# Feed-forward stage of a gated cross-attention block: the turns of the next batch ahead of the adapters' way down, the two output halves back to back

### Which function is being tuned?

```python
x = x + tanh(g_xattn[0]) * xattn(layernorm(x), ctx, ctx, Wq, bq, Wk, bk, Wv, bv, Wo, bo)
x = x + tanh(g_ffn[0]) * ffn(layernorm(x), weight, bias, lora_A, lora_B, starts)

def ffn(x, ...):
    y = einsum('bsd,od->bso', x, weight) + bias
    lo = einsum('bsr,bor->bso', einsum('bsd,brd->bsr', x, A[adapter]), Bw[adapter])
    return y + where(use_lora, lo, 0)
```

### Which lines change?

TensorE's turns of batch i + 1 stood between the two output halves of batch i; they now stand ahead of `lora_down(i)`, and the output halves follow each other with nothing between. The programs of the other engines, all waits, buffers and instructions are the same.

```diff
     def feed_forward(i):
+        turn_x2(i + 1)
         lora_down(i)
         feed(i, 0)
-        turn_x2(i + 1)
         feed(i, 1)
```

### What did one profiled run look like?

One profiled execution on the slowest core, in us unless ns is written; L12 is line 12 of the kernel. 1 busy time (PEld: TensorE's weight loads), 2 busy tenths in 40 slices (PEclk: granted clock), 3 DMA queues, 4 the chain that ended last, 5 costly groups with the idle time before them and its releaser, 6 DMA issues.

```text
span 1706.5 us, 33876 instructions
## 1 busy us (share of the span) xinstructions
PE 1670.8 (98%) x11140; PEld 1433.5 (84%) x11140; DVE 946.0 (55%) x1901; ACT 710.9 (42%) x2627; POOL 503.3 (29%) x408
## 2 busy tenths in 40 slices
PE   6899999999999999999999999999999999999999
PEld 5899999999999877777777777777668888888887
DVE  7554444444443466666666666666654444444442
ACT  4122222222222677777777777777621111111110
POOL 4231113111311455555555555555420000000000
PEclk9999999999999999999999999999999999999999
DMA  7755665566556865655555555556532222222221
GB/s 262 235 184 161 205 199 172 160 188 214 164 172 167 266 153 155 156 161 161 149 147 147 147 147 150 156 155 155 157 123 75 74 74 74 74 74 74 74 78 45
DMA packets 155492, 251.08 MB, mean 147 GB/s; under 512 B 18145, under 2 KB 106081, under 8 KB 155458
## 3 DMA queue, kind: packets, MB, share of 16 engines
q1 hardware_dynamic: 155458, 250.63, 50.2%
HBM read 170.86 MB, written 79.72 MB: 147 GB/s over the span
## 4 chain that ended last, share of the span: by engine, by line
PE 94%; DVE 3%; DMA 2%; ACT 1%; issue 0%; SPq 0%; POOL 0%; ACTq 0%; DVEq 0%
PE bank L585 30%; PE bank L644 21%; PE bank L707 21%; PE bank L609 7%; PE bank L598 6%; PE bank L625 4%; PE bank L691 2%; PE bank L678 2%; PE bank L714 1%; PE bank L713 1%; DMA queries<-q_ring_lo 1%; DVE wide_lo L893 0%; ACT probs L812 0%; DMA raw_x<-in_x_t 0%; DMA cT_raw<-in_ctx 0%
## 5 line engine op out<-in xcount | busy, mean ns | idle before, releaser
L812 ACT ACTIVATE probs<-bank,neg_max 128x128 f32<-128x128 f32 x1024 | 362.8, 367 | 190.5 <-DVE neg_max L1041 190.3
L1277 POOL TENSOR_TENSOR probs<-probs,inv_sum 128x512 f32<-128x512 f32 x256 | 266.5, 1041 | 354.6 <-DVE inv_sum L1047 354.6
L585 PE MATMUL bank<-xT_hi,wide_hi 128*128 128x256 f32 x1024 | 293.0, 286 | 7.9 <-DVE q_ring_lo L933 4.3
L585 PE MATMUL bank<-xT_hi,wide_lo 128*128 128x256 f32 x1024 | 291.5, 285 | 0.0
L585 PE MATMUL bank<-xT_lo,wide_hi 128*128 128x256 f32 x1024 | 291.4, 285 | 0.0
L1038 DVE TENSOR_REDUCE row_max<-bank 128x4 f32<-128x512 f32 x256 | 175.7, 686 | 94.4 <-PE bank L598 94.4
L812 ACT ACTIVATION_READ_ACCUMULATOR probs<-bank,neg_max 128x1 f32 x1024 | 208.0, 203 | 0.0
L585 PEld LDWEIGHTS bank<-xT_hi,wide_hi 128*128 128x128 f32 x1024 | 198.3, 194 | 8.7 <-DVE q_ring_lo L933 4.5
L789 ACT ACTIVATE q_ring_hi<-bank,bq_col 128x256 fp32r<-128x256 f32 x128 | 60.6, 475 | 331.9 <-PE bank L585 323.2
L585 PEld LDWEIGHTS bank<-xT_hi,wide_lo 128*128 128x128 f32 x1024 | 198.4, 194 | 0.0
L585 PEld LDWEIGHTS bank<-xT_lo,wide_hi 128*128 128x128 f32 x1024 | 198.3, 194 | 0.0
(11 more groups left out here) (129 smaller groups left out, 3607.7 us busy)
## 6 DMA issues: line engine op xcount, KB each, us to landing
q_stack<-queries SPq DMA_DIRECT2D x96, 512.0 KB, 6.9
cT_raw<-in_ctx SPq DMA_DIRECT2D x32, 512.0 KB, 6.4
x_nat<-in_x SPq DMA_DIRECT2D x32, 512.0 KB, 6.6
raw_x<-in_x_t SPq DMA_DIRECT2D x32, 512.0 KB, 6.9
queries<-q_ring_hi SPq DMA_DIRECT2D x64, 256.0 KB, 2.6
queries<-q_ring_lo SPq DMA_DIRECT2D x64, 256.0 KB, 2.7
raw_x<-in_x SPq DMA_DIRECT2D x32, 512.0 KB, 8.6
attended<-x_out SPq DMA_DIRECT2D x32, 512.0 KB, 8.0
```

Of the source, the lines that this page charges most:

```text
L585: mm = nc.tensor.matmul(out, weights, data, start=(r == 0), stop=(r == GROUP_MM - 1))
L812: ins = nc.scalar.activation(m.probs[s % 4][:, j, :], m.score_ps[s % 2][:, j * P:(j + 1) * P], ACT.Exp, bias=m.neg_max[:, s, j:j + 1], sca ...
L1277: nc.gpsimd.tensor_tensor(m.probs[s % 4][:, :, :], m.probs[s % 4][:, :, :], m.inv_sum[:, s, :].unsqueeze(2).broadcast_to([P, GROUPS, P]), ...
```

### What were the times without the change?

| what | value |
|---|---|
| median of three runs | 1704.89 us |
| the profiled execution: its own time / its span | 1708.32 us / 1706.5 us |
| granted TensorE clock, mean over the span | 0.993 |
| busy share: PE, PEld, DVE, ACT, POOL | 98%, 84%, 55%, 42%, 29% |
| chain that ended last: share on PE | 94% |
| of it on line 707 (feed), 691 (adapters' way down), 678 (turns) | 21%, 2%, 2% |

### Did it help?

The edit hardly moved the run time (+0.35%).

| what | before | after |
|---|---|---|
| median of eight runs | 1705.47 us (1703.23 to 1706.34) | 1711.47 us (1708.62 to 1713.18) |
| ratio, 95% interval | | 1.0035 [1.0024, 1.0046] |
| the profiled execution: its own time / its span | 1708.32 / 1706.5 us | 1708.85 / 1707.1 us |
| granted TensorE clock, mean over the span | 0.993 | 0.994 |
| busy share: PE, PEld, DVE, ACT, POOL | 98%, 84%, 55%, 42%, 29% | 98%, 84%, 55%, 42%, 30% |

The account below looks back on a forecast made before the run. The prediction took TensorE to set the feed-forward stage's time. From 1704.9 us, it added 4.2 for the wait at the start and 2.0 for the lower clock, less 4.1 for the seams: 1707.0 us, range 1703.0 to 1710.8.

Parts of the forecast that it names:

- The wait at the start: First feed-forward batch: TensorE's turns must wait for the normalised rows of batch 1, some 4.2 us, paid in full.
- The lower clock behind it: Start of the feed-forward stage: an idle TensorE may get a lower clock, slowing the matmuls there; 2 us taken.
- No wait in the steady part: Later feed-forward batches: rows to be turned are normalised in time, so TensorE doesn't wait, with over 1 us to spare.
- The seams: Changes between kinds of matmul in each feed-forward batch: 0.13 us saved for each of 31 batches, 4.1 us.

### Why was the prediction wrong?

**The measured outcome and its main cause.** The change made the kernel 0.35% slower, 1705.47 to 1711.47 us (ratio 1.0035 [1.0024, 1.0046]), because at the start of the feed-forward stage TensorE now waits 4.05 us for the normalised rows of batch 1 (its turns begin 4.2 us late), and then runs some 3 us at the low clock, and 1.6 us more are lost there. Per batch the new order gave back only 0.006 us. With the old order kept in the first batch alone, the loss was gone (ratio 1.000 [0.9991, 1.0009]); with the new order in the first batch alone, all of it was there (1.0039 [1.0026, 1.0053]); and with TensorE's order left as changed, but the rows made earlier by VectorE, it was gone again (0.9999 [0.999, 1.0008]): the stage from attention's last matmul to the kernel's last became 5.78 us shorter than in the changed kernel.

**The wait at the start: right.** The prediction took "some 4.2 us", from the start of the first way down at 1258.19 to the rows at 1262.30, which is 4.11. The trace shows 4.05 us of idle time, ended by the row operation, and turns that begin 4.21 us late. Before the change the turns of batch 1 stood behind the way down and the first output half and began at 1265.23; that gave VectorE 7.0 us more.

**The lower clock behind it: right, 0.4 us too high.** 2 us were taken, a guess from a stretch of late attention in which pauses went with a granted clock of 0.52. Measured: 1.6 us lost behind the wait, at a granted clock of 0.66 over 5 us; 1.5 of them are the clock's. With 16 more matmuls in the wait the clock stayed at 1.00, and the stage from attention's last matmul to the kernel's last became 1.46 us shorter than in the changed kernel, though TensorE did more. The Trainium skill, "TensorE: Matmul & The Clock Gate", section "What's actually happening", says that the low clock is the default and that activity releases it; this trace agrees, with two levels and a fall after the idle time.

**No wait in the steady part: right.** Over 1 us of slack was forecast; the rows are ready at 1409.97, 1.9 us before the turns start at 1411.84.

**The seams: the step that failed.** A seam is a place where TensorE goes from one kind of matmul to another; the loss counted there is what the next start comes later than the usual spacing. The prediction said that joining the two output halves saves the refill behind the turns, 0.09 us, and half of the late start of the way down, in all 0.13 us for each of 31 batches, put at 4.1 us (31 times 0.13 is 4.0). Measured: 13.913 us per batch before, 13.907 after, so 0.006 us per batch and 0.2 in all. The refill did vanish. But the way down, which had started 0.09 us late behind a feed matmul (0.32 us where 0.23 is the rule), now starts 0.17 us late behind the turns (0.96 us after they begin, where a feed matmul starts 0.79 after them). 0.09 + 0.09 before, 0.17 after: nearly the same sum. The prediction had priced the seam that goes and let the one that comes, turns against way down, cost nothing or what the old one did; no row of the kernel before had that pair. With the way down first and the turns behind it, a batch took 13.867 us, 0.046 less than before; that order, the better of the two tried, is worth 1.4 us in the whole stage, and neither came near 0.13 us per batch.

Without the seams' 4.1 us the same sum gives 1704.9 + 4.2 + 2.0 = 1711.1 us, where 1711.5 was measured. That it comes so near is partly luck: the clock term was 0.4 us too high, while the median of the kernel before rose by 0.6 us, from 1704.89 in the first three runs to 1705.47 in eight. Of the 4.5 us between 1707.0 and 1711.5, the seams are 3.9 and this rise 0.6; the clock term, 0.4 too high, is made up by the medians, which differ by 0.4 more than the stage does (6.0 against 5.61).

**What is not settled.** Why the way down starts late behind feed matmuls and behind the turns alike. The profile shows that its first weight load begins together with its first matmul, 0.17 us after the last load of the turns has ended, and puts this down to no wait, while the turns' first load begins at 1411.61, during the matmul before them. The Trainium skill, "TensorE: Matmul & The Clock Gate", section "Architectural detail: the array is 16× 32×32, not 1× 128×128", says that TensorE's queue can pull weight loads ahead of matmuls in flight. The trace agrees inside a run of feed matmuls and for the turns behind one, and not for the way down. Nor does it for what stands behind the way down: the first feed matmul there begins together with its load, 0.18 us after the load before it has ended (1412.25 in the kernel before), and so do the turns where they stood behind the way down (1407.23). Whether its shape (48 columns) or the semaphore it is behind makes the difference was not tried.

### What carries over to other kernels?

A new order inside a loop is judged at its first pass too: what used to be hidden behind work of the stage has nothing to hide behind when it stands first, and an idle TensorE can pay a second time through its clock (here 1.5 us beside a wait of 4.05). A seam that disappears is only half of the sum; price the seam that takes its place, and where no row shows that pair, don't count on a gain. When profiled executions differ by as much as the effect in a part that the change does not touch, measure the stage from a fixed instruction to another: here that gave 5.61 us where the two spans differed by 0.6.

### What did the runs show of the hardware?

A VectorE operation on SBUF alone (tensor_scalar, 128x1024 fp32) that took 0.81 us took 2.82 us when a GpSimd tensor_tensor started 0.07 us before it: it ended 0.55 us after GpSimd's. With no GpSimd operation beside it, at another place of the same program, it took 0.82 us. The Trainium skill, "GPSIMD Engine Reference", section "1. Specifications", has GpSimd's SBUF interfaces shared with VectorE, with contention for VectorE instructions in a 2-port mode or with two SBUF inputs; these numbers fit that, though no row says in which mode the operation ran. That VectorE's operation was held until GpSimd's was nearly over, and did not just run slowly, is the likely reading of this one instance; GpSimd's spans are rough, and a very low rate would give the same row. Other rows show holding in the other direction. In all eight traces a GpSimd weight split (tensor_tensor, 128x1024) began 0.23 to 0.67 us before the end of a VectorE one (128x1024, both inputs in SBUF). It then lasted 2.44 to 2.91 us, and less the overlap that is 2.19 to 2.26 us every time. VectorE's two batch_norm_stats operations beside such a split took 1.28 us, as without one.

Sixteen matmuls that add nothing to the result, put into a wait of TensorE, took 1.46 us off the stage: the granted clock from 1257 to 1262 us was 1.00 in place of 0.66.
